# Preparing the weights and the edge tables in one stage beside the first dense groups

**Profiler page.** One profiled execution on the slowest core, in us unless ns is written; L12 is line 12 of the kernel. 1 busy time (PEld: TensorE's weight loads), 2 busy tenths in 40 slices (PEclk: granted clock), 3 DMA queues, 4 the chain that ended last, 5 costly groups with the idle time before them and its releaser, 6 DMA issues. The chain is left out here.

```text
span 2455.8 us, 51163 instructions
## 1 busy us (share of the span) xinstructions
PE 2066.8 (84%) x12429; PEld 1602.7 (65%) x12429; DVE 1930.8 (79%) x6246; ACT 1531.7 (62%) x4995; POOL 1477.2 (60%) x1755
## 2 busy tenths in 40 slices
PE   2998899888778749998777997567769999899995
PEld 2887777777656639996665996456646666555553
DVE  3656999999769977886775876587768888698885
ACT  0677667666669966775665886477734444355553
POOL 1777888888444545554785773222245666478886
PEclk9999999999889979998999998898879999899998
DMA  5666766666555544655786554344343333212221
GB/s 87 216 224 221 225 225 232 228 223 226 163 164 180 166 151 142 195 177 154 236 255 175 182 194 138 113 133 151 120 129 84 88 87 87 71 51 65 65 65 37
DMA packets 291547, 376.19 MB, mean 153 GB/s; under 512 B 59003, under 2 KB 142897, under 8 KB 291259
## 3 DMA queue, kind: packets, MB, share of 16 engines
q1 hardware_dynamic: 265658, 321.84, 41.5%
q0 software_dynamic: 25600, 51.09, 7.9%
HBM read 167.38 MB, written 206.80 MB: 152 GB/s over the span
## 5 line engine op out<-in xcount | busy, mean ns | idle before, releaser
L1956 DVE SCALAR_TENSOR_TENSOR phase_added<-phase_p_w,relation,phase_added 128x128 f32<-128x128 f32 x1200 | 344.6, 343 | 11.9 <-PE phase_p_w L1870 8.9
L1870 PE MATMUL phase_p_w<-w_rel,phase_rowsT 128*128 128x512 f32 (+1 forms) x600 | 260.3, 527 | 0.4 <-ACT phase_rowsT L1922 0.4
L382 PE MATMUL phase_p_h<-W2c,phase_g 128*128 128x128 f32 x1568 | 207.8, 289 | 59.0 <-ACT phase_g L335 45.0
L540 POOL TENSOR_TENSOR phase_o<-phase_y,phase_r 128x512 f32<-128x512 f32 x98 | 106.6, 1088 | 247.1 <-DVE phase_r L346 246.2
L382 PEld LDWEIGHTS phase_p_h<-W2c,phase_g 128*128 128x128 f32 x1568 | 197.0, 203 | 83.7 <-issue 81.3
L1870 PE MATMUL phase_p_w<-w_rel2c,phase_rowsT 128*128 128x512 f32 (+1 forms) x600 | 245.2, 527 | 0.4 <-ACT phase_rowsT L1922 0.4
L774 POOL DMA_INDIRECT phase_rows<-H,src_row x200 | 196.1, 980 | 57.8 <-issue 39.4
L774 POOL DMA_INDIRECT phase_rows<-X,src_row x200 | 191.0, 955 | 61.9 <-PE phase_p_T L1555 37.1
L320 ACT ACTIVATE phase_sq<-phase_y 128x512 f32<-128x512 f32 x294 | 181.6, 632 | 63.7 <-DVE phase_y L449 60.0
L389 PE MATMUL phase_p_g<-phase_x1T,W 128*128 128x512 f32 x392 | 203.0, 600 | 1.6 <-PEq L665 1.3
L341 DVE TENSOR_REDUCE phase_ss<-phase_sq 128x4 f32<-128x512 f32 x294 | 198.1, 674 | 1.9 <-PEq L909 0.7
(11 more groups left out here) (268 smaller groups left out, 6616.0 us busy)
## 6 DMA issues: line engine op xcount, KB each, us to landing
H<-phase_h SPq DMA_DIRECT2D x196, 256.0 KB, 4.3
X<-phase_x SPq DMA_DIRECT2D x196, 256.0 KB, 3.6
phase_same<-same_keys SPq DMA_DIRECT2D x175, 256.0 KB
phase_xT<-in_x_columns SPq DMA_DIRECT2D x98, 256.0 KB, 3.8
Z<-phase_x SPq DMA_DIRECT2D x98, 256.0 KB, 2.3
phase_x<-X SPq DMA_DIRECT2D x98, 256.0 KB, 3.6
out<-phase_o SPq DMA_DIRECT2D x98, 256.0 KB
H<-R SPq DMA_DIRECT2D x50, 256.0 KB, 2.5
```

The costliest lines, as they stand in the source:

```text
L382: last = self.nc.tensor.matmul(self.P["p_h2"][:, t, :], self.buf(f"g{k}", g)[:, t, :], self.W["W2c"][:, k, :], start=(k == 0), stop=(k == 1))
L1870: nc.tensor.matmul(p_w[(PARTS * (t % UNROLL) + n) % BANKS][:, 0:b - a, :], rowsT[v][:, :], w[:, a:b, :], start=True, stop=True).then_inc(s ...
L1956: nc.vector.scalar_tensor_tensor(out=added[v][r % 2][:, :], in0=p_w[(PARTS * (t % UNROLL) + n) % BANKS][:, r % RG, :], scalar=plane(D["rel ...
```

**Old kernel.**

| what | value |
|---|---|
| median of three runs | 2455.85 us |
| profiled execution, its span | 2455.8 us |
| busy: TensorE, VectorE, ScalarE, GpSimd | 2066.8, 1930.8, 1531.7, 1477.2 us |
| last weight operation on VectorE | starts at 22.88 us, 0.29 us |
| first operation of `source_rows` | table load of ScalarE, 42.59 us |
| first product of `source_rows` on TensorE | 48.46 us |
| TensorE's groups from 70 to 190 us, dense | L389 39.5, L382 35.0, L314 20.0, L309 10.8 us |
| TensorE's groups from 70 to 190 us, edges' | L719 31.1, L720 20.2 us |
| reciprocal of a dense group (L346), three in a group | 165 ns mean |
| 720 to 760 us (`attention_rows`) | VectorE busy 38.87, ScalarE 37.31, TensorE 33.22 of 40 us |
| first gather of `hidden_rows`, the stage after | 914.6 us |

**Task.**

```python
x = layernorm(x + attention(x, src, dst, Wq, bq, Wk, bk, Wv, bv) + x @ Ws + bs)   # 8 heads
x = layernorm(x + gcn(relu(gcn(x, W1, b1)), W2, b2))          # degree-normalised sums, self loops
x = layernorm(x + gat(x, W, a_src, a_dst))                    # 4 heads, softmax over each node's edges
x = layernorm(x + rgcn(relu(rgcn(x, w_rel1, root1, b1)), w_rel2, root2, b2))
# the relation of an edge is argmax(edge_attr_42[:, 16:26])
```

**Change tried.** Both preparations become one stage, `prepare`, within the memory of the dense layers, and it takes the first 20 slots of the dense pass. The weights of the dense layers are loaded and centred first; the others are loaded behind the index rows and centred at the stage's end. The attributes are loaded from ScalarE's queue. `weight_memory` only allocates. The other stages are unchanged, with the same number of slots each, so `attention_rows` gets 56 where it had 76.

```diff
+def prepare(nc, io, W, D, beside):
+
+
+    STEPS = 22
+    DENSE_READY = 2 + 3 * 5
+    places = beside.take(STEPS, 20)
...
+        dense_loads = [
+            (W["Wsc"][:, :], io["L0_gnn_Ws"]), (W["bsc"][:, :], row_vector(io["L0_gnn_bs"])),
+            (W["W2c"][:, :, :], io["L1_gnn_W2"].rearrange("(k p) f -> p k f", k=2)), (W["b2c"][:, :], row_vector(io["L1_gnn_b2"])),
+            (W["W1"][:, :], io["L1_gnn_W1"]), (W["b_W1"][:, :], io["L1_gnn_b1"].rearrange("(k p) -> p k", k=2)),
+        ]
+        other_loads = [
...
+            (W["b4c"][:, :], row_vector(io["L3_gnn_b2"])),
+        ]
...
             @block.sync
             def _(sp):
+                until = on(lambda i: beside.dense.sp(sp, i))
+                for dst, src in dense_loads:
+                    sp.dma_start(dst, src, allow_slow_non_contiguous=True).then_inc(s["dense_loaded"], 16)
+                until(2)
                 for dst, src in ((dst_rows, io["dst"][0:SLOTS]), (next_rows, io["dst"][1:SLOTS + 1]), (src_rows, io["src"])):
                     sp.dma_start(dst[:, :], src.rearrange("(t e) -> t e", e=F)).then_inc(s["rows_loaded"], 16)
                 sp.wait_ge(s["beside_cleared"], 1)
-                sp.dma_start(beside[1:T, 0, :], io["dst"][F - 1:F - 1 + (T - 1) * F].rearrange("(t e) -> t e", e=F)[:, 0:1],
+                sp.dma_start(beside_[1:T, 0, :], io["dst"][F - 1:F - 1 + (T - 1) * F].rearrange("(t e) -> t e", e=F)[:, 0:1],
                              allow_slow_non_contiguous=True).then_inc(s["beside_loaded"], 16)
-                sp.dma_start(beside[:, 1, :], io["dst"][1:SLOTS + 1].rearrange("(t e) -> t e", e=F)[:, F - 1:F],
+                sp.dma_start(beside_[:, 1, :], io["dst"][1:SLOTS + 1].rearrange("(t e) -> t e", e=F)[:, F - 1:F],
                              allow_slow_non_contiguous=True).then_inc(s["beside_loaded"], 16)
-                sp.wait_ge(s["attr_zeroed"], 1)
-                whole = E // F
-                edges = io["edge_attr_42"][:, EMB:EMB + RELATIONS]
-                sp.dma_start(attr[:, 0:whole, :], edges[0:whole * F, :].rearrange("(t e) r -> e t r", e=F),
-                             allow_slow_non_contiguous=True).then_inc(s["attr_loaded"], 16)
-                sp.dma_start(attr[0:E - whole * F, whole, :], edges[whole * F:E, :],
-                             allow_slow_non_contiguous=True).then_inc(s["attr_loaded"], 16)
+                until(8)
+                for dst, src in other_loads:
+                    sp.dma_start(dst, src, allow_slow_non_contiguous=True).then_inc(s["others_loaded"], 16)
+                until(10)
                 sp.wait_ge(s["rows_converted"], 1)
                 sp.dma_start(io["dst_f"].rearrange("(t e) -> t e", e=F), dst_f[:, :]).then_inc(s["dst_stored"], 16)
                 sp.wait_ge(s["rows_converted"], 3)
@@ -580,44 +554,91 @@
                 sp.wait_ge(s["marks_full"], 2)
                 for table, marks in ((io["link_rows"], link_rows), (io["back_rows"], back_rows)):
                     sp.dma_start(table, marks[:, :]).then_inc(s["marks_stored"], 16)
+                until(14)
                 sp.wait_ge(s["dst_stored"], 32)
                 for end, c in enumerate((0, F - 1)):
                     edge_keys = io["dst_f"].rearrange("(t e) -> t e", e=F)[:, c:c + 1].rearrange("t a -> a t")
                     sp.dma_start(end_keys_apart[:, end, :], edge_keys.partition_broadcast(HEADS),
                                  allow_slow_non_contiguous=True).then_inc(s["ends_loaded"], 16)
+                until(STEPS)
                 sp.wait_ge(s["ends_loaded"], 32)
...
             @block.gpsimd
             def _(pool):
                 m.clear_ended(pool)
+                until = on(lambda i: beside.dense.pool(pool, i))
+                pool.memset(W["ident"][:, :], 0.0).then_inc(s["ident_done"], 1)
+                pool.memset(W["eps"][:, :], EPS)
+                pool.memset(W["eps_squared"][:, :], EPS * EPS)
+                pool.memset(W["one"][:, :], 1.0).then_inc(s["ident_done"], 1)
                 pool.memset(attr[:, :, :], 0.0).then_inc(s["attr_zeroed"], 1)
-                pool.memset(beside[:, :, :], -1).then_inc(s["beside_cleared"], 1)
+                pool.memset(beside_[:, :, :], -1).then_inc(s["beside_cleared"], 1)
+                pool.wait_ge(s["ident_done"], 2)
+                pool.affine_select(out=W["ident"][:, :], in_=W["ident"][:, :], compare_op=ALU.not_equal, fill=1.0,
+                                   base=0, pattern=[[-1, F]], channel_multiplier=1).then_inc(s["ident_done"], 1)
+                pool.wait_ge(s["step_done"], DENSE_READY)
+                until(STEPS)
 
             @block.tensor
             def _(pe):
+                until = on(lambda i: beside.dense.pe(pe, i))
+                pe.wait_ge(s["ident_done"], 3)
                 pe.wait_ge(s["rows_converted"], 3)
                 for n, rows_ in enumerate((dst_f, next_f, src_f)):
                     last = nc.tensor.transpose(p_cols[:, n, 0:T], rows_[:, :], W["ident"][0:T, 0:T])
                 last.then_inc(s["cols_transposed"], 1)
+                pe.wait_ge(s["step_done"], DENSE_READY)
+                until(STEPS)
+
+            @block.scalar
+            def _(act):
+                until = on(lambda i: beside.dense.act(act, i))
+                act.wait_ge(s["attr_zeroed"], 1)
+                whole = E // F
+                edges = io["edge_attr_42"][:, EMB:EMB + RELATIONS]
+                act.dma_start(attr[:, 0:whole, :], edges[0:whole * F, :].rearrange("(t e) r -> e t r", e=F),
+                              allow_slow_non_contiguous=True).then_inc(s["attr_loaded"], 16)
+                act.dma_start(attr[0:E - whole * F, whole, :], edges[whole * F:E, :],
+                              allow_slow_non_contiguous=True).then_inc(s["attr_loaded"], 16)
+                act.wait_ge(s["step_done"], DENSE_READY)
+                until(STEPS)
 
             @block.vector
             def _(dve):
-                done = 0
+                until = on(lambda i: beside.dense.dve(dve, i))
+                done = placed_from = 0
 
                 def chained(ins):
                     nonlocal done
                     done += 1
                     ins.then_inc(s["step_done"], 1)
+                    if placed_from:
+                        until(done - placed_from)
                     dve.wait_ge(s["step_done"], done)
...
+                def centred(m_):
+                    chained(nc.vector.tensor_reduce(mean[:, :], m_, AX.X, ALU.add))
+                    chained(nc.vector.tensor_scalar(mean[:, :], mean[:, :], -1.0 / F, None, ALU.mult))
+                    chained(nc.vector.tensor_scalar(m_, m_, mean[:, 0:1], None, ALU.add))
+
                 for r in range(RELATIONS):
-                    chained(nc.vector.memset(order[:, r:r + 1], float(RELATIONS - r)))
+                    last = nc.vector.memset(order[:, r:r + 1], float(RELATIONS - r))
+                chained(last)
+                dve.wait_ge(s["ident_done"], 3)
+                dve.wait_ge(s["dense_loaded"], 16 * len(dense_loads))
+                chained(nc.vector.tensor_tensor(W["Wsc"][:, :], W["Wsc"][:, :], W["ident"][:, :], ALU.add))
+                for m_ in (W["Wsc"][:, :], W["bsc"][:, :]):
+                    centred(m_)
                 dve.wait_ge(s["rows_loaded"], 48)
                 for f, i in ((dst_f, dst_rows), (next_f, next_rows), (src_f, src_rows)):
                     nc.vector.tensor_copy(f[:, :], i[:, :]).then_inc(s["rows_converted"], 1)
+                for m_ in (W["W2c"][:, 0, :], W["W2c"][:, 1, :], W["b2c"][:, :]):
+                    centred(m_)
+                placed_from = done
+
                 dve.wait_ge(s["beside_loaded"], 32)
-                nc.vector.tensor_copy(beside_f[:, :], beside[:, :, :].rearrange("t s a -> t (s a)")).then_inc(s["beside_converted"], 1)
+                nc.vector.tensor_copy(beside_f[:, :], beside_[:, :, :].rearrange("t s a -> t (s a)")).then_inc(s["beside_converted"], 1)
                 dve.wait_ge(s["beside_converted"], 1)
                 dve.wait_ge(s["rows_converted"], 3)
                 for n, marks in enumerate((link_rows, back_rows)):
@@ -642,8 +663,16 @@
                                                 order[:, :].unsqueeze(1).to_broadcast([F, T, RELATIONS]), ALU.mult))
                 chained(nc.vector.tensor_reduce(best[:, :], score[:, :, :], AX.X, ALU.max))
                 chained(nc.vector.tensor_tensor(D["relation"][:, :, :], score[:, :, :], wide(best), ALU.is_equal))
+                dve.wait_ge(s["others_loaded"], 16 * len(other_loads))
+                for m_ in (W["root2c"][:, :], W["b4c"][:, :]):
+                    centred(m_)
+                for a, w in ((a_src, w_src), (a_dst, W["w_dst"][:, :])):
+                    p = prod[:, :].rearrange("p (h d) -> p h d", h=GAT_HEADS)
+                    chained(nc.vector.tensor_tensor(p, Wgat, a[:, :].rearrange("p (h d) -> p h d", h=GAT_HEADS), ALU.mult))
```

(50 more changed lines are left out.)

**After the run.** Run time stayed within half a per cent, down by 0.23%.

The kernel with the change took 2450.21 us in the median of 17 runs (2445.03 to 2453.9), the kernel before 2454.74 us in 17 runs beside them (2450.02 to 2461.54). The ratio is 0.9977 with a 95% interval of 0.9967 to 0.9987: 4.5 us less, 0.23%. The profiled execution after has a span of 2447.9 us.

The account below looks back on a forecast made before the run. The prediction took TensorE to bound the source-row stage and VectorE the attention-rows stage. 9 us saved, 16 paid and 15 returned made 8 us less, 2448 us, with 2436 to 2461 us in 8 of 10 cases.

Parts of the forecast that it names:

- The start: Merged preparation stage: predicted to end near 33 us instead of near 42.1 us, 9 us less.
- the landing of the attributes: Merged start: attributes leave ScalarE's queue at about 2 us and land by some 13 to 16 us.
- The source-row stage: Bound by TensorE; five more full dense groups in place of the ramp, predicted to cost +16 us.
- the price of a dense group there: Source-row stage: dense part of a 6.7 us step, shared out by groups' busy times, some 4.5 us.
- the first products and the idle start: Source-row stage: three first products move ahead, leaving +19 us; dense products in the idle start return about 3.
- The attention-rows stage: Bound by VectorE, ScalarE close behind; five fewer dense groups return 12 to 17 us, say 15.
- The rival with a slower end: Attention rows return only 6 us, TensorE charges 19, start saves 5: 2464 us; chance of over 0.3% slower 0.19.

**Why the prediction was right in direction and range, and which terms were off.**

The forecast was 2448 us, 8 us less, from three terms: 9 us saved at the start, 16 us paid in the source-row stage, 15 us returned in the attention-rows stage. Measured were 4.5 us less by the medians, inside the range and on the forecast side. Its likeliest single outcome was over 0.3% faster; it came to 0.23%. The profiles put the three terms at 6.5 to 8.0, 19.1 to 20.2 and 19.0 to 19.1 us. The last two were each 3 to 4 us too small in the forecast, and these errors cancel, which is luck. The stages of the profiles add up to 8 us less, where the medians say 4.5, so each of these sizes is good to a few us.

**Main cause of the outcome.** The merged start with its first dense groups is worth 13.9 us: with it, and with no dense work taken off the attention rows, the kernel took 2441.14 us against 2455.07 before, ratio 0.9942. The merged stage without any dense groups in it was worth 9.5 us (2444.7 against 2454.16). In the profiles of the kernel before and of the one with 2441.14 us, 8.0 us of the gain lie in the start (next stage at 34.58 us against 42.58), and 6.3 us in the source-row stage, whose first dense products are then done already. The change gives 9.3 us of the 13.9 back (2450.41 us in runs beside these), because the later stages kept their numbers of slots. So the 20 slots came off the last stage, the attention rows, and the source-row stage did five groups more. That shift alone, put into the kernel before, made it slower by 6.1 us (2460.3 against 2454.16).

**The start: predicted 9 us, measured 6.5 and 8.0 us in two profiles of the change.** The step that failed is the landing of the attributes, predicted at 13 to 16 us from the 9.7 us that they had taken. They landed at 21.4 and 19.8 us. Before, the weights had landed when they were issued; now they ran beside the weights. This is the busy share of the 16 DMA engines in 40 equal slices from 0 to 45 us, in tenths, first before and then after:

```profile
...
DMA  0196412257954200000000439999997507000014
...
DMA  0128999999999999254594289200523205998607
...
```

After, the engines are 90% busy or more from 4.5 to 18 us. With the other weights held back until the attributes had landed, the attributes took 13.7 us instead of 19.4, but then the weights came late, and the stage ended no earlier. The Trainium skill, "DMA: Bandwidth & Descriptors", section "Issuing engines are not separate DMA queues", says that transfers from different issuing engines run on the same 16 DMA engines and interleave, and that issuing from several engines saves only the sequencer's time. By that rule a queue of their own should not make the transfers faster, and the trace agrees: with the attributes back on SyncE's queue the next stage began at 35.74 us, with ScalarE's at 36.13 and 34.55 us. The late landing was offset in part. Between the attributes and the stage's end at 33 us the forecast left 17 to 20 us, and 14.7 were needed, so the end came at 34.6 and 36.1 us.

**The source-row stage: predicted +16 us, measured +19.1 and +20.2.** The mis-sized term is the price of a dense group there, put at 4.5 us by sharing a step out by the busy times of TensorE's groups. These overlap, so the shares are not prices. The starts of the products give the price already in the kernel before. In its timeline of TensorE from 100 to 114 us, L719, the source rows' products, opens a step, and L389 the dense products in it:

```profile
...
107.01 0.39 PE L719 MATMUL phase_p_apart<-phase_table,phase_sources 128*128 128x128 f32 x2
...
108.71 1.10 PE L389 MATMUL phase_p_g<-phase_x1T,W 128*128 128x512 f32 x2
...
113.63 0.39 PE L719 MATMUL phase_p_apart<-phase_table,phase_sources 128*128 128x128 f32 x2
...
```

The dense products fill 4.92 us of a step of 6.62. The runs agree: five groups more in the source-row stage of the kernel before cost 24.5 us (223.1 against 198.6 us for the stage), 4.9 us a group. Beside the merged start they cost 26.5 us (218.8 against 192.3), of which 24.2 lie behind the stage's first product with the sources. Against that the groups that moved ahead returned 6.3 us (192.3 against 198.6 us in the kernel before), with 28 products and 4.7 us of TensorE less in the stage and 1.6 us less idle. The prediction had about 6.5 for the first products and the idle start together.

**The attention-rows stage: predicted 15 us back, measured 16.4 to 19.1.** It was 17.3 us for the shift beside the merged start, 16.4 for the shift alone, 19.0 and 19.1 for the whole change against the kernel before. The last two hold 1 to 2 us of spread, as the stage took 206.4, 205.4 and 204.6 us in three kernels that all give it 76 slots. VectorE's busy time fell by 16.4 us there, 3.3 us a group. The prediction had put a group at 2.4 to 3.1 us of VectorE; the mean durations that it added up come to 3.2, and the stage returned all of that.

That TensorE's stage charges more for a group than VectorE's returns was the prediction's mechanism, and it held. For the five groups alone it had 22.5 us against 15, a loss of 7.5. Measured were 24.5 against 17.6 us with the shift alone (16.4 of the attention rows and 1.2 of the weights of edges) and 26.5 against 17.3 beside the merged start, a loss of 6.9 and of 9.2 us. What brought the forecast's 16 and 15 so near each other was the part that the first products and the idle start return.

**The rival with a slower end** had the attention rows hide their dense work, 6 us back. They did not: 16.4 us at the least came back.

**What to carry to other kernels.**

Work that runs beside stages in a fixed order is not free to move: handing it on earlier takes it from the last stage and gives it to all that stand before, so price it at the engine that bounds each, and set the later stages' shares anew when a new stage takes some (here 9.3 us of 13.9). Price one unit of such work by the starts of its products in a full step (here 4.9 us a group) or by the difference between two runs with more and fewer of it, not by shares of busy time that overlap (4.5 us). Loads of many small pieces that are put side by side share the DMA engines whatever queue they come from; count their sum, not the longest.

**What the runs showed of the hardware.**

The 12,530 packets of the attributes, in the page's part on DMA queues of the kernel after (packets, MB, share of 16 engines' span), stand on a queue of their own:

```profile
...
q1 hardware_dynamic: 253128, 321.34, 41.0%
...
q10 hardware_dynamic: 12530, 0.50, 0.4%
...
```

From their issue to VectorE's first use of them they took 10.1 us before, and 10.3 us when they were issued on SyncE's queue ahead of the other weights, whose loads then left that queue only from 14.48 us on. Beside the weights they took 17.9 to 19.4 us. The second issue, of 3.3 KB, held its queue for 7.49 us on SyncE and for 14.14 us on ScalarE beside the weights; issues on SyncE's queue stretched too, two loads by head from 0.57 us each to 2.61 and 2.03 us. ScalarE's first operation, a table load, starts only at 28.72 us, so its held queue cost nothing here. Which of the weights' loads slow the attributes most was not tried.
